# Turning softmax probability tiles on TensorE: transpose mode or an fp32 product with the identity

**Trace summary.** One profiled execution on the slowest core, in us unless ns is written; L12 is line 12 of the kernel. 1 busy time (PEld: TensorE's weight loads), 2 busy tenths in 40 slices (PEclk: granted clock), 3 DMA queues, 4 the chain that ended last, 5 costly groups with the idle time before them and its releaser, 6 DMA issues. The chain is left out here.

```text
span 3679.6 us, 60340 instructions
## 1 busy us (share of the span) xinstructions
PE 2941.1 (80%) x16617; PEld 2153.6 (59%) x16617; DVE 1635.1 (44%) x4704; ACT 1170.1 (32%) x2964; POOL 1039.2 (28%) x1132
## 2 busy tenths in 40 slices
PE   2788888888888889799526579987999747999977
PEld 1555555555555556588513358875666545677755
DVE  3455454555455454200751124436666461344433
ACT  1334333333333334222201136661212122344421
POOL 1111111111111111000127731227665127221156
PEclk9677666666666676799556679998999857999988
DMA  4655455555555454200112223332111212111123
GB/s 103 126 103 103 94 96 97 93 101 96 97 96 97 92 100 70 48 19 15 65 46 65 64 78 113 113 102 56 39 42 33 46 52 63 45 47 48 48 56 92
DMA packets 247958, 272.05 MB, mean 74 GB/s; under 512 B 63058, under 2 KB 230205, under 8 KB 244629
## 3 DMA queue, kind: packets, MB, share of 16 engines
q1 hardware_dynamic: 220118, 221.80, 28.6%
q0 software_dynamic: 27648, 47.90, 4.6%
HBM read 161.66 MB, written 107.84 MB: 73 GB/s over the span
## 5 line engine op out<-in xcount | busy, mean ns | idle before, releaser
L340 POOL TENSOR_TENSOR a_rstd<-a_bna,a_half 108x3 f32<-108x3 f32 x64 | 54.3, 854 | 839.1 <-DVE a_bna L329 839.1
L581 DVE TENSOR_REDUCE a_nmax<-a_S 108x2 f32<-108x342 f32 (+1 forms) x288 | 132.8, 465 | 280.2 <-PE a_S L569 273.3
L589 ACT ACTIVATE a_P<-a_S,a_nmax 108x171 f32<-108x171 f32 (+1 forms) x576 | 191.4, 386 | 174.4 <-DVE a_nmax L581 171.9
L611 ACT COPY a_PT<-a_T 108x342 f32<-108x342 f32 (+1 forms) x288 | 117.5, 408 | 325.4 <-PE a_T L601 294.5
L2004 POOL DMA_INDIRECT h_rows<-e_ys,h_pst x192 | 196.6, 1024 | 57.5 <-issue 56.5
L1566 POOL DMA_INDIRECT e_xs<-e0s_xst,e0s_pst x192 | 189.4, 986 | 64.3 <-issue 64.3
L441 PE MATMUL a_A<-a_xnT,a_w_qk 96*96 96x324 f32 x512 | 193.4, 533 | 9.2 <-DVE a_kT L466 7.0
L566 PE MATMUL a_S<-a_window,a_identb 108*108 108x342 bf16 (+1 forms) x288 | 123.8, 430 | 62.8 <-issue 30.0
L492 POOL TENSOR_TENSOR a_parts<-a_residue,a_parts 96x648 bf16<-96x648 f32 x64 | 90.3, 1410 | 262.8 <-ACT a_parts L485 262.8
L1782 POOL COPY e1x_w2b<-e_w 128x576 f32 x88 | 71.8, 816 | 306.7 <-PE e1x_y L1822 291.9
L347 DVE TENSOR_REDUCE a_pooled<-a_xin 84x14 f32<-84x896 f32 x128 | 136.6, 1072 | 28.2 <-DMA a_xin<-x 28.2
(11 more groups left out here) (384 smaller groups left out, 7162.3 us busy)
## 6 DMA issues: line engine op xcount, KB each, us to landing
a_stack<-a_parts_dram SPq DMA_DIRECT2D x384, 121.5 KB, 5.0
a_xin<-x SPq DMA_DIRECT2D x32, 1176.0 KB
a_parts_dram<-a_parts SPq DMA_DIRECT2D x64, 364.5 KB, 3.8
e_xs<-a_zeros SPq DMA_DIRECT2D x16, 1062.0 KB, 10.6
e0x_xb<-e_xs SPq DMA_DIRECT2D x177, 96.0 KB, 1.9
e_ys<-e0x_yo SPq DMA_DIRECT2D x177, 96.0 KB, 1.6
e_xs<-a_zeros SPq DMA_DIRECT2D x16, 528.0 KB, 11.4
e1x_xb<-e_xs SPq DMA_DIRECT2D x88, 96.0 KB, 1.9
```

The costliest lines, as they stand in the source:

```text
L581: dve.tensor_reduce(nmax[:, u % 3, :], Sb[u % 2][0:TC, 0:2 * w].rearrange("p (e k) -> p e k", e=2), AX.X, ALU.max, negate=True).then_inc(n ...
L589: ins = act.activation(P[u % 3][:, e, KW - w:KW], Sb[u % 2][0:TC, e * w:(e + 1) * w], ACT.Exp, bias=nmax[:, u % 3, e:e + 1])
```

**Starting point.**

| Quantity | Value |
|---|---|
| Time, median of 3 runs | 3692.9 us (3670.31 to 3701.17) |
| Time of the profiled execution | 3681.31 us |
| Span of the profiled execution | 3679.6 us |
| TensorE (PE) busy | 2941.1 us, 80% of the span |
| VectorE (DVE) busy | 1635.1 us, 44% |
| ScalarE (ACT) busy | 1170.1 us, 32% |
| Mean granted TensorE clock of the core | 0.783 of full speed |

**Computes.**

```python
scores = jnp.einsum('bhqe,bhke->bhqk', q, k) * scale
mask = (j > i) | (j <= i - WINDOW)
scores = jnp.where(mask, jnp.float32(-10000.0), scores)
attn = jax.nn.softmax(scores, axis=-1)
ao = jnp.einsum('bhqk,bhke->bhqe', attn, v)
```

**Modification.** The two kinds of turning product lose the transpose mode and become ordinary fp32 products: the probability tile stays the stationary operand, the identity the moving one, and the result goes to the same place in PSUM.

```diff
             for e in range(2):
-                mm = pe.transpose(Tb[0:TC, e * TC:(e + 1) * TC], P[u % 3][:, e, TC:KW], ident[0:TC, 0:TC])
+                mm = pe.matmul(Tb[0:TC, e * TC:(e + 1) * TC], P[u % 3][:, e, TC:KW], ident[0:TC, 0:TC],
+                               start=True, stop=True)
             if c:
                 for e in range(2):
-                    mm = pe.transpose(Tb[0:TC, KW + e * WB:KW + (e + 1) * WB], P[u % 3][0:WB, e, 0:TC], ident[0:WB, 0:WB])
+                    mm = pe.matmul(Tb[0:TC, KW + e * WB:KW + (e + 1) * WB], P[u % 3][0:WB, e, 0:TC], ident[0:WB, 0:WB],
+                                   start=True, stop=True)
             mm.then_inc(T_full, 1)
```

**Predicted.** TensorE was taken to set the pace in the attention stage: 220 us added at the low clock, some 180 us at the mixed clock, about +130 us after idle time, so 3820 us, range 3650 to 3910.

**Effect.** Run time went up by 3.4%.

| | Before | After |
|---|---|---|
| Time, median of 4 runs | 3681.61 us (3666.47 to 3701.17) | 3810.02 us (3800.1 to 3815.78) |
| Span of the profiled execution | 3679.6 us | 3814.0 us (execution 3815.78 us) |
| TensorE busy | 2941.1 us | 3106.8 us |

The ratio of the times is 1.0343, with a 95% interval from 1.028 to 1.0405: about 128 us slower. The prediction was 3820 us.

A forecast was written before the change was run, and what follows sets the result against it.

The forecast's parts named there:

- TensorE sets the pace there: Attention stage: TensorE is busy 168.16 of 200 us, at a granted clock averaging 0.68.
- The price of a product: Turning products at the low clock: extra of 0.255 us for each wide one, 0.19 us for each narrow one.
- by doubling: Narrow turning products: another 0.19 us each, as an estimate, on top of the transpose's 0.19 us at the low clock.
- the sum: Added turning at the low clock: 576 x 0.255 + 384 x 0.19 = 147 + 73 = 220 us.
- The row that gave 0.5 us: Four fp32 products of L735, 108 columns wide: eight records in 2.02 us, 0.25 us a record at the low clock.
- the share of full clock: Attention stage: about 36% of the time at full clock, so 220 us low or 110 us full gives some 180.
- What idle time takes up: Attention stage: the 16% in which TensorE is idle takes up a quarter to a third, leaving about +130 us.
- the strongest way to the other side: Attention stage: plain products raise the clock to a mean of 0.9, ending near 3560 us; faster by over 1%: 0.18.
- the slightly earlier rise: Granted clock in the attention stage: held likelier than the large rise to 0.9; no size given.

**Why the prediction was right, and which of its terms were off.**

**The outcome.** The kernel became 128 us slower (3681.61 to 3810.02 us), as forecast (+130 us), and the main cause is TensorE time: over the attention stage the turning of the probability tiles took 364 us in place of 191. The larger part of that is a second record, since a plain fp32 product with the identity leaves two where a transpose leaves one. With every transpose issued twice, which makes as many records, turning took 301 us, 110 of the 173 us more, and the kernel took 3741.8 us, 1.97% over the kernel before (3671.07 us in the runs beside it). The smaller part is the load of 108 fp32 stationary columns, which plain records do not hide where they stream only 63 columns (the narrow products): at the low clock (granted 0.50, 1.2 GHz) four narrow plain records took 0.91 us and four narrow transposes 0.59. With that load cut from 108 to 63 columns in the narrow products alone (the turned tile then lacks 45 of its 108 rows), four of them took 0.61 us and the kernel took 3753.88 us, 2.15% over the kernel before in place of the 3.43% of the change. The wide products stream 108 columns, and there four plain records took 0.90 us against 0.86 for four transposes.

**TensorE sets the pace there.** Right. TensorE was busy 1188 of 1394 us of the stage before, and ScalarE's copy of the turned tile, which was already waiting 294.5 us in all for the narrow transposes, waited 459.4 us after. VectorE and ScalarE have as much work as before (722 us busy in the stage against 720, and 520 against 519).

**The price of a product.** The forecast counted two records for a plain product, which is right, but its sum was right by two errors that cancel, and that was luck. It took 0.5 us for a wide product at the low clock from another fp32 product of 108 streamed columns; a wide one measured 0.45 us, so the extra was 0.20 us and not 0.255. The narrow products were put at a further 0.19 us each, by doubling; it was 0.265 us, since doubling counts the second record and not the longer load. So 576 wide and 384 narrow products cost 115 + 102 = 217 us at the low clock, where the sum had 147 + 73 = 220. The row that gave 0.5 us is itself an average: by the starts in its trace, its four records with 128 stationary columns took 0.35 us each, and its four with 64 columns, which start in pairs, 0.14 us. The forecast matched the 108 streamed columns, and neither kind has the 108 stationary columns of the product that it priced. With the narrow products alone made plain the kernel took 3756.53 us, 2.22% over the kernel before; that is two thirds of the loss, though these products have about half of the added TensorE time (102 of 217 us) and the sum had given them one third (73 of 220 us). Why the measured time leans further to them is told under the clock. Together with the share of full clock the added turning was forecast at 180 us and measured 173.

**What idle time takes up.** The forecast was that TensorE's idle time would take up a quarter to a third of the added turning; it took 36 of 173 us, 21%. TensorE's idle time fell from 205 to 169 us. A further 8 us went as the rest of the stage ran a little shorter, so that 129 us were left.

**The clock.** The forecast named as the strongest way to the other side that plain products raise the clock where transposes do not. They did not: the granted clock of the stage averaged 0.67 before and after, so the slightly earlier rise that it held likelier does not show in the mean either. The section on PE-mode transpose in the Trainium skill, TensorE: Matmul & The Clock Gate, says that the full clock does not engage for the transpose mode. By that rule the change should have gained full clock; the trace here does not show it, and with every transpose issued twice the mean was 0.69, not lower. But the clock is not without part in the times: the rest of the stage, which no kernel touched, ran from 32 us less to 4 us more than before, and the less the higher the mean clock. With the wide products alone made plain, turning gained 91 us in all and yet the kernel took only 3700.95 us, 0.76% over the kernel before, since idle time gave up 35 us and the rest of the stage ran 32 us shorter at a mean clock of 0.69. With the narrow products alone made plain, turning gained 98 us, idle time gave up only 16 us and the rest ran 4 us longer at 0.66, so nearly all of it reached the time. What shifts the stretches at 2.4 GHz was not settled.

**On the load of the stationary operand.** The runs show 1.66 ns more for each stationary column of a plain fp32 record at 1.2 GHz, where 63 columns are streamed, with 63 rows in both cases. The Trainium skill, TensorE: Matmul & The Clock Gate, section on what each phase is for, says that the time of a weight load goes with the count of columns and that rows do not matter. The trace agrees as far as it goes: the narrow records, with 63 rows, and the wide ones, with 108, took 0.2275 and 0.225 us on average, though for the wide ones the 108 streamed columns alone would give nearly that, as their transposes show (0.86 us for four).

**What to carry to other kernels.**

Turn fp32 tiles in transpose mode: on a TensorE that sets the pace, the plain product with the identity cost 0.45 us for each tile at 1.2 GHz against 0.19 to 0.245 us. When pricing a short fp32 product, count its records first, and then look at the columns of its stationary operand: with 108 of them, plain records that streamed 63 columns cost as much as those that streamed 108. And where the granted clock swings between its levels, expect parts of a change not to add up by some 1% of the time, and read the cost of a part from its own records at one level.

**What the runs showed that was not expected.**

- One after another, plain fp32 records with 108 stationary columns start 0.18 us apart at 1.2 GHz whether they stream 108 columns or 63, while transposes of the same tiles start 0.18 and 0.105 us apart. In transpose mode the load of the same 108 columns hides even behind 63 streamed ones; a wide plain record is no slower than a wide transpose, there are only two of them.
- The rest of the stage, which no kernel touched, took from 966 to 1002 us, in the order of the mean granted clock: 1002 us at 0.66, 990 and 998 us at 0.67, 979 us at 0.68, 966 and 970 us at 0.69. Its length times that clock is 661 to 669 us in all six kernels, so within the rounding of the clock the spread goes with the clock; that is one execution of each kernel.
- Twice the transposes came out at a higher mean clock (0.69) than once (0.67).
